# GpSimd normalizes every second row tile of the first sequence, and projections begin at the sixth tile

### What is the reference?

```python
# x: (16, 2048, 1024) float32, 16 heads of 64
def layernorm(x):
    return (x - mean(x, -1)) / sqrt(var(x, -1) + 1e-5)

h = layernorm(x)
q, k, v = split_heads(h @ W_qkv)                     # per head: 2048 x 64
ret = einsum('bhts,bhsd->bhtd', (q @ k.T) * decay, v) + (q @ past_kv) * 1024
x = x + group_norm_per_sequence(ret)

h = layernorm(x)
gates = sigmoid(h @ Ws), sigmoid(h @ Wd)             # top 3 of 5 experts per head
q5, k5, v5 = h @ Wq, h @ Wkv                         # weighted sums over experts by the gates
o = softmax(q @ k.T / 8) @ v
x = x + sum_over_heads_and_experts(mask_d * (o @ Wo))
```

### What does the change do?

GpSimd normalizes the tiles of odd index of the first sequence, with its own semaphore `nrp`; VectorE keeps the even ones and all of the second sequence. Blocks begin at tile index 5, and at indices 11 and 15 the block is one of `qkv(1)`: q blocks 0 and 1 of the second pair, counted by their own semaphore `qk1`. Their weights are issued by GpSimd at tile 3 (`wA3`), the two other kinds of that pair later. The loads of x from tile 7 on wait until the first third of the first pair's weights has landed. The first retention stage has ten blocks of `qkv(1)` to interleave instead of twelve.

```diff
--- before.py
+++ after.py
@@ -33,8 +33,8 @@
 
 SEMS = (
     "c0", "const", "tp", "xe", "pkvz", "pkvd", "pkv", "mbz", "wsd", "whl", "wlow", "dg0", "dg1",
-    "idb", "xl0", "xl1", "xl2", "bs", "lst", "lnl", "rstd", "nrs", "nmr", "nrm", "th0", "th1", "tl0", "tl1",
-    "wA0", "wA1", "wA2", "wB0", "wB1", "pj", "qk", "vv", "qg", "kt0", "kt1", "kd", "st", "sm", "um", "rec", "mb", "ro", "re", "rs", "rst0", "rst1", "rst2", "rst3",
+    "idb", "xl0", "xl1", "xl2", "bs", "lst", "lnl", "rstd", "nrs", "nmr", "nrm", "nrp", "th0", "th1", "tl0", "tl1",
+    "wA0", "wA1", "wA2", "wA3", "wB0", "wB1", "pj", "qk", "qk1", "vv", "qg", "kt0", "kt1", "kd", "st", "sm", "um", "rec", "mb", "ro", "re", "rs", "rst0", "rst1", "rst2", "rst3",
     "gnv", "gnr", "gna", "gnw", "rrl", "tm", "xb", "x1", "xst0", "xst1", "xst2", "hic", "lo", "lge", "gc", "gat",
     "wF0", "wF1", "wF2", "gt", "gq", "ac", "su", "qt0", "qt1", "sq", "mx", "nq", "gm", "ga", "gd", "bc", "vo",
     "sg", "ex", "pv", "rl", "oe", "wo", "mp", "zm", "zs", "zd0", "zd1", "md", "zp", "zg", "zt", "ze", "yv",
@@ -142,8 +142,8 @@
     for t in range(NT):
         for _ in range(3):
             step("ln1", 0)
-        if t >= 7:
-            step("qkv", 0)
+        if t >= 5:
+            step("qkv", 1 if t in (11, 15) else 0)
     rest("ln1", 0)
     rest("qkv", 0)
     for q in range(2 * NP):
@@ -354,6 +354,20 @@
             else:
                 eng.wait_ge(s[f"th{n % 2}"], 16 * ((n - NT) // 2 + 1))
 
+        def normalized(eng, n):
+
+            if n < NT and n % 2:
+                eng.wait_ge(s["nrp"], n // 2 + 1)
+            else:
+                eng.wait_ge(s["nrm"], n + 2 if n < NT else n + 1)
+
+        def copied(q, kind, blk):
+
+            return "vv" if kind == 2 else "qk1" if q == 1 and kind == 0 and blk < 2 else "qk"
+
+        def qk_copied(eng, q, n):
+            eng.wait_ge(s["qk"], q * 8 + n - (2 if q else 0))
+
         def lo_landed(eng, m):
             eng.wait_ge(s[f"tl{m % 2}"], 16 * (m // 2 + 1))
 
@@ -424,7 +438,7 @@
                     n = b * 16 + t
                     yield
                     yield
-                    sy.wait_ge(s["nrm"], n + 1)
+                    normalized(sy, n)
                     if n >= 13 and n + 3 < 34:
                         load_x(n + 3)
                     if b:
@@ -434,7 +448,7 @@
             def transpose_k(q, u):
                 if q:
                     sy.wait_ge(s["um"], q * 2)
-                sy.wait_ge(s["qk"], q * 8 + (8 if u else 4 if q == 0 else 6))
+                qk_copied(sy, q, 8 if u else 4 if q == 0 else 6)
                 sy.dma_start_transpose(
                     out=kd[:, u * 1024:(u + 1) * 1024].rearrange("p (c j) -> p c j", c=8),
                     in_=kB[q % 2][:, u * 1024:(u + 1) * 1024]).then_inc(s[f"kt{u}"], 16)
@@ -600,7 +614,10 @@
             sy.dma_start(out=cols[:, :], in_=d["c_cols"]).then_inc(s["c0"], 16)
             load_x(0)
             sy.dma_start(out=identb[:, :], in_=d["c_identb"]).then_inc(s["idb"], 16)
-            for n in range(1, NT):
+            for n in range(1, 7):
+                load_x(n)
+            sy.wait_ge(s["wA0"], 16)
+            for n in range(7, NT):
                 load_x(n)
             for t_, key in ((g128, "c_g128"), (kdec, "c_kdec"), (meanm, "c_mean"), (two, "c_two")):
                 sy.dma_start(out=t_[:, :], in_=d[key]).then_inc(s["const"], 16)
@@ -615,12 +632,12 @@
                 sy.wait_ge(s[f"yo{k}"], 16 * ((32 - k + 5) // 6))
 
         def gpsimd_program(g):
-            def weights_b(q):
+            def weights_b(q, kinds=(0, 1, 2)):
                 p = q % NP
-                for kind in range(3):
+                for kind in kinds:
                     g.dma_start(out=wB[q % 2][:, kind * 1024:(kind + 1) * 1024].rearrange("p (u j) -> p u j", u=2),
                                 in_=d["Wqkv"][p, kind * 2:kind * 2 + 2].rearrange("u p j -> p u j")).then_inc(
-                                    s[f"wB{q % 2}" if q else f"wA{kind}"], 16)
+                                    s[f"wA{kind}" if q == 0 else "wA3" if q == 1 and kind == 0 else f"wB{q % 2}"], 16)
 
             def weights_f(i, parts=(0, 1)):
                 p, kind = i // 3 % NPF, i % 3
@@ -633,16 +650,29 @@
                                     s[f"wF{kind}"], 16)
 
             def ln1(b):
-                yield
+                for t in range(NT if b == 0 else 0):
+                    yield
+                    if t % 2:
+                        g.wait_ge(s["rstd"], t + 1)
+                        if t >= 2:
+                            hi_landed(g, t - 2)
+                        g.tensor_scalar(out=hi[t % 2][:, :], in0=x_buffer(t), scalar1=mv[:, 2 * t:2 * t + 1],
+                                        scalar2=rstd[:, t:t + 1], op0=OP.subtract, op1=OP.mult).then_inc(s["nrp"], 1)
+                    if t == 3:
+                        weights_b(1, (0,))
+                    yield
+                    yield
 
             def qkv(q):
+                for _ in range((8, 2)[q] if q < 2 else 0):
+                    yield
                 if q + 1 < 2 * NP:
                     if q:
                         g.wait_ge(s["vv"], q * 4)
                     else:
                         g.wait_ge(s["xa14"], 16)
                         g.wait_ge(s["xa15"], 16)
-                    weights_b(q + 1)
+                    weights_b(q + 1, (0, 1, 2) if q else (1, 2))
                 yield
 
             def ret(q):
@@ -651,7 +681,9 @@
                 for blk in range(4):
                     if blk == 0:
                         g.wait_ge(s[f"dg{q % 2}"], 32 * (q // 2 + 1))
-                        g.wait_ge(s["qk"], q * 8 + 8)
+                        qk_copied(g, q, 8)
+                        if q == 1:
+                            g.wait_ge(s["qk1"], 2)
                     if q:
                         g.wait_ge(s["ro"], (q - 1) * 4 + blk + 1)
                     c0 = blk * 512
@@ -848,7 +880,7 @@
                 for t in range(NT):
                     yield
                     yield
-                    te.wait_ge(s["nrm"], t + 1)
+                    normalized(te, t)
                     if t >= 2:
                         te.wait_ge(s["xe"], t - 1)
                     for a in range(NCT):
@@ -859,18 +891,20 @@
 
             def qkv(q):
                 w, x_ = wB[q % 2], xn[q // NP]
-                if q:
-                    te.wait_ge(s[f"wB{q % 2}"], 48 * ((q + 1) // 2))
+                if q >= 2:
+                    te.wait_ge(s[f"wB{q % 2}"], 48 * ((q + 1) // 2) - 16 * (q % 2))
                 if q == NP:
                     hi_landed(te, 30)
                     hi_landed(te, 31)
                 for kind, blk in blocks(q):
                     if q == 0 and blk == 0:
                         te.wait_ge(s[f"wA{kind}"], 16)
-                    if q == 0 and kind == 0:
+                    if q <= 1 and kind == 0:
                         te.wait_ge(s["xe"], blk * 4 + 4)
+                    if q == 1 and blk == 0:
+                        te.wait_ge(s["wB1" if kind else "wA3"], 32 if kind else 16)
                     if kind < 2:
-                        ps = bank("qk")
+                        ps = bank(copied(q, kind, blk))
                         for a in range(NCT):
                             mm = te.matmul(ps[:, :], w[:, kind * 1024 + a * 128:kind * 1024 + (a + 1) * 128],
                                            x_[:, a * T + blk * 512:a * T + (blk + 1) * 512], start=(a == 0),
@@ -921,7 +955,9 @@
                                            stop=(hh == 1))
                     mm.then_inc(s["ro"], 1)
 
-                te.wait_ge(s["qk"], q * 8 + 8)
+                qk_copied(te, q, 8)
+                if q == 1:
+                    te.wait_ge(s["qk1"], 2)
                 if q == 0:
                     te.wait_ge(s["const"], 16 * NCONST)
                 yield
@@ -1133,11 +1169,13 @@
                         x_landed(v, n + 1)
                         stats(n + 1, t + 1)
                     yield
-                    v.wait_ge(s["rstd"], n + 1)
-                    if n >= 2:
-                        hi_landed(v, n - 2)
-                    v.tensor_scalar(out=hi[n % 2][:, :], in0=x_buffer(n), scalar1=mv[:, 2 * t:2 * t + 1],
-                                    scalar2=rstd[:, t:t + 1], op0=OP.subtract, op1=OP.mult).then_inc(s["nrm"], 1)
+                    if n >= NT or n % 2 == 0:
+                        v.wait_ge(s["rstd"], n + 1)
+                        if n >= 2:
+                            hi_landed(v, n - 2)
+                        v.tensor_scalar(out=hi[n % 2][:, :], in0=x_buffer(n), scalar1=mv[:, 2 * t:2 * t + 1],
+                                        scalar2=rstd[:, t:t + 1], op0=OP.subtract, op1=OP.mult).then_inc(
+                                            s["nrm"], 1 if n >= NT else 2)
                     yield
                     yield
 
@@ -1522,7 +1560,7 @@
                     n, ps = next(ring)
```

(2 more changed lines are left out.)

### Where does the old version spend its time?

How to read it: one execution, slowest core, us unless ns; L and a number is a source line. 1 busy time by engine, 2 the same in 40 slices (tenths; PEclk the granted TensorE clock), 3 DMA queues, 4 the chain that set the end, 5 groups by cost and what they waited for, 6 DMA issues and landing times.

```text
span 1767.0 us, 50723 instructions; the slowest of 8 cores (1752.8 to 1767.0 us)
## 1 busy us (share of the span) xinstructions
PE 1664.9 (94%) x17613; PEld 1044.8 (59%) x17789; DVE 1054.3 (60%) x2181; ACT 1017.3 (58%) x1819; POOL 916.7 (52%) x1164
## 2 busy tenths in 40 slices
PE   4999998998998899999999999999999999999988
PEld 2666656566665566566666665666556565555454
DVE  7575655587786544645545445556675667663456
ACT  4555545767631257666757655555655554665664
POOL 1133224777646976767776645444545444434232
PEclk9999999999999999999999999999999999999999
DMA  8899956998963645535534323222223332320545
GB/s 225 148 158 181 177 99 113 226 200 214 182 103 80 129 86 119 115 76 112 102 82 76 71 34 55 44 42 40 45 52 101 66 68 58 66 60 26 159 150 204
DMA packets 267994, 191.85 MB, mean 109 GB/s; under 512 B 201698, under 2 KB 242788, under 8 KB 267748
## 3 DMA queue, kind: packets, MB, share of 16 engines
q1 hardware_dynamic: 227844, 143.63, 35.0%
q0 software_dynamic: 39904, 44.96, 17.0%
HBM read 152.24 MB, written 41.94 MB: 110 GB/s over the span
## 4 chain that ended last, share of the span: by engine, by line
PE 73%; DVE 7%; issue 7%; ACT 6%; POOL 3%; DMA 2%; SPq 1%; DVEq 0%; ACTq 0%; POOLq 0%
PE PJ L995 40%; PE PJ L875 9%; PE U L1053 6%; PE S L1040 4%; PE PJ L884 4%; ACT P L1669 4%; PE RB L1040 3%; PE PJ L1063 2%; DVE prod L1330 1%; DVE Mf L1191 1%; DMA xlT<-lo 1%; PE S L900 1%; DVE zs L1428 1%; POOL lo L694 1%; PE PJ L1091 1%
## 5 line engine op out<-in xcount | busy, mean ns | idle before, releaser
L995 PE MATMUL PJ<-wF,xn 128*128 128x512 bf16 (+3 forms) x6047 | 892.8, 299 | 29.2 <-DVE prod L1330 14.5
L995 PEld LDWEIGHTS PJ<-wF,xn 128*128 128x128 bf16 x6144 | 514.4, 98 | 352.5 <-issue 107.8
L1330 DVE TENSOR_TENSOR prod<-PJ,gatesf 128x512 bf16<-128x512 f32 (+3 forms) x768 | 349.1, 486 | 480.0 <-PE PJ L995 476.8
L1669 ACT ACTIVATE P<-S,bias 128x512 bf16<-128x512 f32 x512 | 323.7, 684 | 416.0 <-PE S L1040 411.4
L731 POOL TENSOR_TENSOR acc<-prod 128x256 f32<-128x256 bf16 x192 | 129.1, 673 | 410.7 <-DVE prod L1330 408.8
L875 PE MATMUL PJ<-xn,wB 128*128 128x512 bf16 x972 | 234.1, 383 | 8.7 <-DMA xn<-hi 2.1
L1053 PEld LDWEIGHTS U<-va,P 128*128 128x128 bf16 x4096 | 156.0, 98 | 41.1 <-issue 10.9
L1669 ACT ACTIVATE P<-PJ,bias 128x512 bf16<-128x512 f32 x256 | 178.5, 697 | 0.0
L1669 ACT ACTIVATE P<-RB,bias 128x512 bf16<-128x512 f32 x256 | 176.2, 688 | 0.0
L1053 PE MATMUL U<-va,P 128*128 128x65 bf16 x4096 | 168.1, 194 | 0.9 <-DVE oall L1394 0.9
L734 POOL TENSOR_TENSOR acc<-acc 128x256 f32<-128x256 f32 x192 | 142.8, 744 | 27.8 <-POOL acc L732 0.4
(11 more groups left out here) (124 smaller groups left out, 2088.4 us busy)
## 6 DMA issues: line engine op xcount, KB each, us to landing
xs<-x SPq DMA_DIRECT2D x51, 512.0 KB, 4.8
wF<-Wkv POOLq DMA_DIRECT2D x32, 640.0 KB, 8.6
x1d<-xs SPq DMA_DIRECT2D x32, 512.0 KB, 5.1
wB<-Wqkv POOLq DMA_DIRECT2D x48, 256.0 KB, 8.4
wF<-Wq POOLq DMA_DIRECT2D x16, 640.0 KB, 8.5
x1s<-x1d SPq DMA_DIRECT2D x17, 512.0 KB, 3.7
y<-x1s SPq DMA_DIRECT2D x17, 512.0 KB, 4.4
rr<-rd SPq DMA_DIRECT2D x32, 256.0 KB, 4.9
```

The source lines that it names most:

```text
L995: mm = te.matmul(ps[:, o:o + c1 - c0], xn[b][:, a * T + t * 128:a * T + (t + 1) * 128], wF[kind][:, a * 640 + c0:a * 640 + c1], start=(a = ...
L1330: v.tensor_tensor(out=prod[gc % 3][:, i % 2 * 640 + c0:i % 2 * 640 + c1].rearrange("p (e j) -> p e j", j=64), in0=ps[:, o:o + c1 - c0].rea ...
L1669: sc.activation(out=P[f % 4][hh][:, :], in_=SR[(2 * k + hh) % 4][:, :], func=AF.Exp, bias=bias[:, b0 + hh:b0 + hh + 1], scale=0.125).then_ ...
```

### How fast was the old version?

| | before |
|---|---|
| median of 3 runs | 1770.93 us (1764.36 to 1773.59) |
| profiled execution, its own time | 1768.87 us |
| span of its slowest core (core 2) | 1767.0 us |
| spans of the 8 cores | 1752.8 to 1767.0 us |
| granted TensorE clock, by core | 0.989 to 0.995 |
| TensorE matmul busy | 1664.9 us (94%) |
| VectorE busy | 1054.3 us (60%) |
| ScalarE busy | 1017.3 us (58%) |
| GpSimd busy | 916.7 us (52%) |
| DMA | 191.85 MB, mean 109 GB/s |

### What did the forecast say?

VectorE paces the start, then TensorE, over 90% busy, sets the end. First block 7.2 us earlier, less 1.2 us of transposes, is 6.0; less 1 us in retention, net about 5 us: 1765.5 us, range 1760 to 1770.

### What happened to the run time?

Slower: a run takes 1.9% more time than it did.

The change makes the kernel slower. The two comparable executions took 1798.0 and 1802.6 us, and the ratio to the kernel before is 1.0186 (95% interval 1.0153 to 1.0218), some 33 us; 1765.5 us was forecast. A ratio is to the kernel before as it was timed beside the changed one, with medians of 1766.1 to 1767.7 us, and not to the 1770.93 us of three earlier executions.

The account below looks back on a forecast made before the run.

Parts of the forecast that it names:

- GpSimd's duration, estimated at about 2 us: First stage: GpSimd's normalization of one odd tile, 1,024 elements, takes about 2 us, from its 128x512 multiply at 1,171 ns.
- Hidden between two odd tiles: First stage: GpSimd's normalization of about 2 us fits unseen in the 3.8 us between two odd tiles.
- Tiles every 1.9 us at the start, so that the first block comes 7.2 us earlier: Kernel start: tiles every 1.9 us, not 2.28; first block behind the sixth tile near 24.5 us, not 31.74.
- The loads keep up: First stage: loads of x arrive in time; the last two tiles landed by 39.75 us, the sixteenth is wanted near 46.
- 1 us for the two blocks missing from the first retention stage: First retention stage: two blocks fewer to fill waits, its last two outputs behind each other with an eviction between; costs 1 us.
- 6.0 were forecast: First stage: the 7.2 us earlier start less 1.2 us for the transposes of tiles seven and eight gains 6.0 us.
- about 5 us were forecast: Whole kernel: net gain after 1 us is taken off the 6.0 us for the first retention stage.
- The way to the other side: First stages: retention idles for both missing blocks (2 x 1.79 us), held-back loads and slow GpSimd delay tiles; 1775 us; slower 0.04.

### Why was the prediction wrong?

**Main cause.** The kernel lost 1.9% because GpSimd's normalization of the odd row tiles lies in a closed ring of waits that had no slack. Put alone into the kernel before, it took that kernel to 1795.4 us (ratio 1.0145); taken alone out of the changed kernel, it left 1771.3 us (ratio 1.0019), against 1798.0 and 1802.6 us for the whole change. In the first of these two runs up to 3.1 us of TensorE's waiting had another cause: weights that GpSimd issues came 34 us later than before, behind its last normalization.

**GpSimd's duration, estimated at about 2 us: wrong.** It was scaled from a two-input bfloat16 multiply of 128x512 at 1.17 us. The tile of 128x1024 in float32 took 3.8 us, against 0.81 on VectorE, 4.7 times as long. The Trainium skill, in "GPSIMD Engine Reference", section 4.1, calls GpSimd about two times slower for two-input operations and roughly at line rate for one input; for this one-input operation with two scalars the measurement is another, and decides.

**"Hidden between two odd tiles": wrong, and the step that turned the sign.** The prediction compared GpSimd's busy time with the time between odd tiles, as if GpSimd could start whenever it was free. It can't: it waits for the tile's inverse deviation, which ScalarE, in its program order, makes only after it has evicted (copied out of PSUM) the block that follows the last odd tile. The ring in the changed kernel runs from the start of one of GpSimd's normalizations at 45.98 us over its end at 49.80, the transposes at 50.05, the block at 50.50, its eviction at 52.48 and the deviation at 53.35 to the next normalization at 53.78: 7.80 us in all, where the kernel before took 4.7 for two tiles and two blocks. The ring with VectorE in GpSimd's place would take 4.8 us by these numbers (an estimate: 7.80 less the 3.0 us that GpSimd adds, 3.82 - 0.81), as long as TensorE needs anyway, so it has no slack and the 3.0 us come out as waiting: TensorE waited 2.5 to 3.3 us at each of the five odd tiles behind the first block and 27.6 us in all on the slowest core. Three measurements show that it is the ring. With the deviations made further ahead, the same 3.8 us instruction left TensorE at most 0.67 us of waiting per odd tile behind the first block, and the kernel took 1776.6 us. With half of the columns on GpSimd the instruction shrank by 1.43 us, the ring by 1.36, and the kernel took 1780.9. And GpSimd sat idle for 25.7 us in front of its normalizations, so it had time enough.

**Tiles every 1.9 us at the start, so that the first block comes 7.2 us earlier: wrong for the same reason.** Ahead of the first block GpSimd waits for a deviation that ScalarE makes only behind its copy of the last odd tile's transposes, and two tiles took 6.9 us (GpSimd's starts at 21.45 and 28.32), against 4.6 before. The first block came at 33.15 us instead of the forecast 24.5. With VectorE normalizing the odd tiles too, it came at 24.7 to 25.5 us on six cores and at 27.1 and 27.3 on two. That is no match with 24.5: the forecast was counted from 31.74, the start on a core whose first tiles come late, and in the kernel before four cores start at 29.4 to 30.0 and four at 31.7 to 32.3. Core against core of the same kind, and with the loads not held back either, the start is 4.7 to 4.9 us earlier, two tiles of 2.28 us, and not 7.2; the rest was to come from GpSimd's help.

**"The loads keep up": wrong, but hidden.** The check was made for the sixteenth tile, and the tile that mattered was the eighth, the first load that is held back until the first weights are in. With VectorE normalizing, VectorE waited 4.97 us for it and TensorE 3.71; without the hold that kernel's first group-norm statistic, which VectorE takes in the first retention stage, came at 75.6 us and not at 78.3 (medians of the eight cores), and the kernel took 1767.0 us and not 1771.3, though the intervals of the two ratios overlap (1.0006 to 1.0032, and 0.9994 to 1.0022). In the kernel with GpSimd the first stage ended no earlier without the hold: that statistic came at 99.7 us against 99.5.

**1 us for the two blocks missing from the first retention stage: too small.** With VectorE normalizing and no held loads, core 0 began the first retention's scores at 61.60 us, against 61.67 before, with two blocks of 1.79 us more behind it: that is what the earlier start gave once the transposes of two tiles were paid, 3.6 us, where 6.0 were forecast. Between 60 and 145 us TensorE then waited 3.3 us for ScalarE's evictions and casts, on every core, 2.2 more than the 1.1 it waited on core 0 before. When the third pair's first products of k and v came up there, at 116.5 us against 117.5, 1.0 us was left, and between the medians of the eight cores (116.2 and 116.1) nothing. So even the early start without GpSimd made no difference that can be measured (1767.0 us, ratio 1.0008, interval 0.9994 to 1.0022), where about 5 us were forecast.

**The way to the other side.** The prediction named a slow GpSimd with held-back loads and idle retention stages as its strongest rival, with 1775 us and a chance of 4% for slower. The slow GpSimd was the right kind of cause, the held-back loads stayed hidden behind it, and the size was 23 to 28 us short, since 3.0 us for each of eight odd tiles weren't counted.

**The clock.** A second, smaller cost came with some of the waits. These are stretches of core 2 of the changed kernel (length, busy us of PE, PEld, DVE, ACT and POOL, then granted clock, DMA share, GB/s). The first begins behind a wait of 3.29 us for GpSimd, the second behind one of 3.30, the third goes on from the second without a wait, the fourth begins behind 3.29 again:

```profile
50.00:52.60 2.60, 2.55 (x23) 1.63 (x24) 1.81 (x5) 1.13 (x2) 0.00 (x0) 1.00 0.00 0
57.90:61.70 3.80, 3.78 (x16) 1.63 (x17) 1.77 (x5) 1.01 (x1) 0.00 (x0) 0.57 0.01 4
61.70:64.10 2.40, 2.40 (x17) 1.17 (x15) 0.00 (x0) 1.88 (x4) 0.77 (x1) 0.98 0.00 0
67.40:70.50 3.10, 3.10 (x17) 1.45 (x18) 0.03 (x1) 1.01 (x1) 1.17 (x2) 0.70 0.32 94
```

The granted clock of the second is 0.57 of full speed, so most of it ran at the lower level, 1.2 GHz. The block in it took 3.58 us, against 1.89 at full clock: 1.7 us lost. In the fourth, at 0.70, the block took 2.84 us, and with the transposes and the block behind it (1.06 us against 0.61, 2.30 against 1.95) that is 1.75 us more. Behind the first of these waits, as long as the others, the clock stayed full. The Trainium skill, in "TensorE: Matmul & The Clock Gate", part 1, says that an idle array falls back to 1.2 GHz; the trace shows it behind two of these three waits of 3.3 us and not behind the third.

### What carries over to other kernels?

Before work moves to a slower engine, follow the chain that leads from its result back to its own next input, program order of the engines between included, and compare the sum of that ring with the bottleneck's own time for the same stretch; a comparison of busy times misses it. If the ring has no slack, make the inputs further ahead first: here making the deviations further ahead gave back 19 of the 25 us of delay in the first stage, with the slow instruction untouched. An engine that also issues transfers issues them late when its new work waits. And when work is pulled forward, look at what it filled where it stood, and check the arrival of the first delayed load, not of the last.

### What did the hardware show that I had not expected?

- GpSimd's subtract-and-multiply of 128x1024 float32 to bfloat16 took 3.78 us, and of 128x512 2.35 us: 2.8 ns a column and 0.92 us fixed, by the two sizes.
- Beside it, five of six VectorE normalizations stayed at 0.81 us (one took 1.59), and the six GpSimd ones stayed within 3.77 and 3.88 us; GpSimd's first of all took 4.25. With the deviations made further ahead, two of VectorE's took 1.21 and 1.65 us. The Trainium skill, in "GPSIMD Engine Reference", section 8, names contention between GpSimd and VectorE's two-port modes; these durations show little of it, and no run here tells which mode VectorE was in. Beside other work of GpSimd they show more: in the kernel before one normalization of VectorE took four times the usual 0.81 us, with a memset of GpSimd inside it and a transfer that GpSimd issued ahead of that. No run separates the two.

```profile
11.12 3.23 DVE L1139 TENSOR_SCALAR hi<-xs,mv,rstd 128x1024 bf16<-128x1024 f32 x1
...
12.05 1.74 POOL L822 MEMSET Mb<- 128x1920 bf16 x1
```

- The DMA engines were busy about nine tenths or more of their time from about 6 to 33 us in the kernels looked at, so the order of the loads decides which tile or weight is late: with the weights first, VectorE waited 5.0 us for the eighth tile; with the tiles first, one core of eight waited 1.2 us for the weights.
